# Moments of two layer normalisations: eight small POOL instructions in place of seven on DVE

## The chip, the cores and the metric

The kernel runs on one core of one Trainium2 chip. The metric is the device time of one execution in microseconds (us); the time before is the median of 3 runs, 1347.51 us (1346.36 to 1348.71). Engines are named as in the profile: PE is TensorE, DVE is VectorE, ACT is ScalarE, POOL is GpSimd (the pool engine of the change), SP issues most DMAs.

## The reference, cut to what matters

```
x = layernorm(x + performer_attention(x))     # x is (16, 1024, 256); 16 heads of 16, 64 random features
x = layernorm(x + group_attention(x))         # groups of 16 rows, softmax attention among the 64 groups
def layernorm(x):
    m = mean(x, -1);  v = var(x, -1)
    return (x - m) / sqrt(v + 1e-5)
```

The change concerns `m` and `v` of both normalisations, over rows of 256 numbers.

## The kernel before

The 16384 rows are cut into NC = 32 chunks of 512 rows, four tiles of 128 rows each; two chunks make one batch. A first pass over the chunks (`step1`, up to about 457 us) makes key features and the context sums. The second pass (`step2`) runs 32 + 5 steps, and each step works on several chunks in different stages: queries of chunk c, attention output, residual and first normalisation of chunk d = c - 1, pooling of chunk c - 2, and parts of the second block (`f1` to `f6`) for a batch whose chunks are done. The first seven steps and the last ten are written out; the steps between run in a hardware loop of four steps per round. Every engine has its own program, written out by hand in one fixed order, and waits for the others on semaphores. An engine that waits holds back everything behind it in its own list.

The places around the change:

- `bstats` (L845) makes the statistics of the first normalisation, one `bn_stats` per tile (L848), four per step. `f6stats` (L826, L829) does so for the second, eight tiles per batch: tiles 0 to 3 at the end of an even step, 4 to 7 in the odd step after it. A `bn_stats` row holds two counts, two means and two sums of squared deviations, each over half of the row, so mean and variance have to be put together from them.
- `moments` (L800 to L814) does that on DVE in seven small instructions on 128x4 (first normalisation) or 128x8 numbers (second), with four waits on its own earlier results. It leaves the negative mean and the variance plus epsilon.
- `ln1` (L351) and `ln2` (L358) on POOL then raise the variance to the power -0.5 (L354, L360) and multiply by the negative mean (L356, L362).
- `out_norm` (L383, L385) on POOL writes the second normalisation's result, four tiles at a time; `x1_out` (L573, L578) on ACT writes the first one's, and waits for `ln1` and for `out_norm`, whose source buffer it overwrites.
- `attn_norm` (L388, L390) and `bnorm` (L364, L366) on POOL come next in POOL's list; PE's transposes `f3` (L1196) wait for the first, DVE's `bnorm` (L790) and then PE's `numden` (L1128) for the second. ACT's `bnewton` (L571) stands between the two halves of `x1_out`.

POOL's order at the end of a step is said by these lines:

```
if k.f6 is not None:
    ln2(k.f6)
    ot_free(k.f6)
if k.b:
    ln1(c - 1)
if k.f6 is not None:
    out_norm(k.xf, range(0, 4))
```

`k.f6` holds in odd steps from 5 on. "Odd to even" below means the border between an odd step and the even one after it, where `ln2`, `ln1` and `out_norm` follow each other on POOL; at "even to odd" there is `ln1` alone.

Of the kernel before, what the change touches and what calls it, by code (L numbers as in the profile page):

```python
# [28 lines left out]
ALU = mybir.AluOpType  # L29
# [4 lines left out]
B, S, E = 16, 1024, 256  # L34
# [3 lines left out]
T = CH // P  # L38
# [7 lines left out]
LN_EPS = 1e-5  # L46
# [7 lines left out]
def performer_kernel(nc, x, xt, wq, wk, wv, wvs, wo, proj, cols, rows, fq, fk, fv, fo, consts, out):  # L54
    ctx = ExitStack()
    with ctx:
        def sb(name, shape, dt=F32):
            return ctx.enter_context(nc.sbuf_tensor(name, shape, dt))

        def sem(name):  # L60
            return ctx.enter_context(nc.semaphore(name))
# [29 lines left out]
        mhalf = sb("mhalf", [P, 8])  # L91
        bhl = sb("bhl", [P, 2, P], F32R)
        bst = sb("bst", [P, T, EH, P], F32R)
# [47 lines left out]
        bst6 = sb("bst6", [P, T, 6])  # L141
        mom = sb("mom", [P, T, 2])
        nmean = sb("nmean", [P, T])
        rstd = sb("rstd", [P, T])
# [12 lines left out]
        bst62 = sb("bst62", [P, 8, 6])  # L157
        mom2 = sb("mom2", [P, 8, 2])
        nmean2 = sb("nmean2", [P, 8])
        rstd2 = sb("rstd2", [P, 8])  # L160
# [5 lines left out]
            nst fsc sc1 sc2 xsbd svr svd comb  # L166
            aqp aqH aqsq aqL add amx abr abH abL bwr axr
            kcp kcs kcd k1r k1d k2r k2d
            bdd be bnr bln brc brt bru brm bot byr bz bst bve bve0 brs brs0 bx1 plr pld p2r p2d
            f1r f1q f1d f2r f2m f2s f2e f2t f2n f2a f3r f3d f4r f4d f5r f5d f5l f6r f6z f6st f6ve f6ve0 f6rs f6rs0 f6o gsum""".split()  # L170
        s = {n: sem(n) for n in names}
        x_in = [sem(f"x_in{i}") for i in range(2)]
        x2_in = [sem(f"x2_in{i}") for i in range(2)]
# [9 lines left out]
        def need(eng, name, n):  # L183

            if not isinstance(n, int) or n > 0:
                eng.wait_ge(s[name], n)
# [135 lines left out]
        def _(pl):  # L322
# [19 lines left out]
            def residual(i, par, c):  # L342

                if isinstance(c, int) and c == 0:
# [3 lines left out]
                pl.tensor_tensor(xr[par][:], xs[par][:], bo2[:].unsqueeze(1).to_broadcast([P, T, E]),  # L348
                                 ALU.add).then_inc(s["axr"], 1)

            def ln1(d):  # L351

                pl.wait_ge(s["bve"], d + 1)
                pl.tensor_tensor(rstd[:], rstd[:], mhalf[:, 0:T], ALU.pow).then_inc(s["brs0"], 1)  # L354
                pl.wait_ge(s["brs0"], d + 1)
                pl.tensor_tensor(nmr[:], nmean[:], rstd[:], ALU.mult).then_inc(s["brs"], 1)  # L356

            def ln2(b):  # L358
                pl.wait_ge(s["f6ve"], b + 1)
                pl.tensor_tensor(rstd2[:], rstd2[:], mhalf[:], ALU.pow).then_inc(s["f6rs0"], 1)  # L360
                pl.wait_ge(s["f6rs0"], b + 1)
                pl.tensor_tensor(nmr2[:], nmean2[:], rstd2[:], ALU.mult).then_inc(s["f6rs"], 1)  # L362
# [275 lines left out]
        def _(dve):  # L638
# [156 lines left out]
                dve.tensor_tensor(bhl[:, 1, :], bank[:, TB, 0:P], bhl[:, 0, :].bitcast(F32),  # L795
                                  ALU.subtract).then_inc(s["abL"], 1)

            LN1N, LN2N = T + 5, 8 + 5

            def moments(st, tmp, mean, var, seq, n, done, rounds):  # L800

                dve.tensor_tensor(tmp[:, :, 0], st[:, :, 1], st[:, :, 4], ALU.subtract).then_inc(s[seq], 1)
                dve.tensor_tensor(tmp[:, :, 1], st[:, :, 2], st[:, :, 5], ALU.add).then_inc(s[seq], 1)
                dve.tensor_tensor(mean[:], st[:, :, 1], st[:, :, 4], ALU.add).then_inc(s[seq], 1)
                dve.wait_ge(s[seq], n + 1)
                dve.scalar_tensor_tensor(tmp[:, :, 0], tmp[:, :, 0], 0.25, tmp[:, :, 0], ALU.mult,
                                         ALU.mult).then_inc(s[seq], 1)
                dve.wait_ge(s[seq], n + 3)
                dve.tensor_scalar(mean[:], mean[:], -0.5, None, ALU.mult).then_inc(s[seq], 1)
                dve.wait_ge(s[seq], n + 4)  # L810
                dve.scalar_tensor_tensor(tmp[:, :, 1], tmp[:, :, 1], 1.0 / E, tmp[:, :, 0], ALU.mult,
                                         ALU.add).then_inc(s[done + "0"], 1)
                dve.wait_ge(s[done + "0"], rounds)
                dve.tensor_scalar(var[:], tmp[:, :, 1], LN_EPS, None, ALU.add).then_inc(s[done], 1)  # L814

            def f5(b):
                dve.wait_ge(s["f5d"], b + 1)
                dve.tensor_tensor(og[NG:2 * NG, :], bank[0:NG, MB, 0:E], og[0:NG, :].bitcast(F32),
# [6 lines left out]

            def f6stats(b, buf, tiles):  # L826
                dve.wait_ge(s["f6z"], 4 * b + (tiles[-1] + 2) // 2)
                for t in tiles:
                    dve.bn_stats(bst62[:, t, :], buf[:, t, :]).then_inc(s["f6st"], 1)  # L829
                if tiles[-1] == 7:  # L830
                    dve.wait_ge(s["f6st"], LN2N * b + 8)
                    need(dve, "f6o", 8 * b)
                    moments(bst62, mom2, nmean2, rstd2, "f6st", LN2N * b + 8, "f6ve", b + 1)

            def bz(d, par, n):

# [7 lines left out]

            def bstats(d):  # L845
                dve.wait_ge(s["bz"], 2 * d + 2)
                for t in range(T):
                    dve.bn_stats(bst6[:, t, :], z[:, t, :]).then_inc(s["bst"], 1)  # L848

            def bmoments(d):  # L850
                dve.wait_ge(s["bst"], LN1N * d + T)
                moments(bst6, mom, nmean, rstd, "bst", LN1N * d + T, "bve", d + 1)

            def step2(i, r):
                k = Step(i, r)
                c, d, par = k.c, k.c - 1, k.par
                if k.a:
                    rowmax(c, 0)
                if k.f3 is not None:
                    f2b(k.f3)  # L860
                if k.b:
                    bcheck(d, 0)
                if k.a:
                    rowmax(c, 1)
                    rowmax(c, 2)
                if k.b:
                    bnorm(d, 0)
                if k.a:
                    rowmax(c, 3)
                    bias(c)  # L870
                if k.b:
                    bcheck(d, 1)
                if k.q:
                    query(k.n, k.npar, 0)
                    query(k.n, k.npar, 1)
                if k.b:
                    bnorm(d, 1)
                if k.f3 is not None:
                    f5(k.f3)
                if k.f1 is not None:  # L880
                    f1(k.f1)
                if k.b:
                    bz(d, 1 - par, 0)
                if k.f3 is not None:
                    f6(k.f3, 0, k.xf)
                if k.ctx is not None:
                    k1(k.ctx)
                    k2(k.ctx)
                if k.f3 is not None:
                    f6(k.f3, 1, k.xf)  # L890
                if k.f6 is not None:
                    f6(k.f6, 2, k.xf)
                    f6(k.f6, 3, k.xf)
                    f6stats(k.f6, k.xf, range(4, 6))
                if k.b:
                    bz(d, 1 - par, 1)
                if k.f6 is not None:
                    f6stats(k.f6, k.xf, range(6, 8))
                if k.b:
                    bstats(d)  # L900
                    bmoments(d)
                if k.f1 is not None:
                    f2a(k.f1)
                if k.f3 is not None:
                    f6stats(k.f3, k.xf, range(0, 4))

            run_steps(dve, step2)


# [482 lines left out]
```

## Time and profile before

| | before |
|---|---|
| median of 3 runs | 1347.51 us |
| the profiled execution, its own time | 1347.7 us |
| its span, first to last instruction | 1345.9 us |
| PE busy | 1140.9 us (85%) |
| DVE busy | 873.0 us (65%), 1800 instructions |
| ACT busy | 761.4 us (57%) |
| POOL busy | 417.8 us (31%), 451 instructions |
| chain that ended last, by engine | PE 53%, DVE 22%, issue 12%, POOL 7%, ACT 4% |
| mean granted clock of PE | 0.962 of full speed |

The span is the time between the first and the last instruction of the profiled execution; its own time is 1.8 us longer. A busy share is an average over both passes; what a change costs is read from the place where it lies, that is from the chain of waits and from the order of time there.

### The profile page before, as it was taken

The page shows a single profiled execution, that of the slowest core. Times are in us where ns is not written, and L with a number is a line of the kernel's source. Part 1 is how long each engine was busy: PE and PEld are TensorE (multiplying, and loading weights), DVE is VectorE, ACT ScalarE, POOL GpSimd, SP SyncE. Part 2 cuts the span into 40 slices and gives each one's busy share as a digit, 9 for nine tenths or more (in the row PEclk, how much of TensorE's full clock was granted, in tenths as well). Part 3 has the DMA queues.
Part 4 walks back from the last instruction along what each step waited for, and adds up shares of the span by engine and source line. Part 5 has one row for each costly group of instructions (what it writes and reads, how often), then busy time and mean ns, then how long its engine had stood idle before and what let it go on. Part 6 is the DMA issues. An engine that isn't in the chain of part 4 may idle for free.

```text
span 1345.9 us, 35226 instructions
## 1 busy us (share of the span) xinstructions
PE 1140.9 (85%) x14100; PEld 836.0 (62%) x14100; DVE 873.0 (65%) x1800; ACT 761.4 (57%) x1240; POOL 417.8 (31%) x451
## 2 busy tenths in 40 slices
PE   2999999999999778997988888888888888888762
PEld 2888888888888645565565565565565555555431
DVE  2666766766676435667667767767867766867623
ACT  3766676667667245646555555555655655555520
POOL 3121212112121112324524524524424434434313
PEclk9999999999999889999999999899999999999965
DMA  5423333342433221222142142133133123121001
GB/s 203 143 103 133 118 116 127 107 140 93 140 105 129 95 106 54 64 97 85 58 133 85 53 134 87 53 110 110 53 102 118 53 91 125 57 88 54 7 32 63
DMA packets 59053, 128.58 MB, mean 96 GB/s; under 512 B 4080, under 2 KB 45552, under 8 KB 50816
## 3 DMA queue, kind: packets, MB, share of 16 engines
q1 hardware_dynamic: 58304, 125.79, 27.7%
q0 software_dynamic: 704, 2.17, 0.5%
q8 instruction: 31, 0.51, 0.2%
q14 instruction: 14, 0.11, 0.0%
HBM read 73.42 MB, written 54.53 MB: 95 GB/s over the span
## 4 chain that ended last, share of the span: by engine, by line
PE 53%; DVE 22%; issue 12%; POOL 7%; ACT 4%; DMA 1%; SPq 1%; DVEq 0%; ACTq 0%; POOLq 0%
PE bank L1142 9%; PE bank L925 7%; PE bank L1128 6%; PE bank L998 4%; PE bank L914 4%; PE bank L916 4%; PE bank L915 4%; DVE stab L752 3%; DVE negc L659 3%; DVE bst L848 3%; POOL ef L385 3%; DVE oT L790 2%; DVE bst L829 2%; PE bank L1177 2%; ACT kq L453 2%
## 5 line engine op out<-in xcount | busy, mean ns | idle before, releaser
L925 PE MATMUL bank<-pbH,kq 64*128 64x256 f32 x2048 | 231.6, 300 | 52.8 <-DVE stab L752 47.0
L925 PEld LDWEIGHTS bank<-pbH,kq 64*128 64x128 f32 x2048 | 174.5, 189 | 100.9 <-DVE stab L752 59.1
L549 ACT ACTIVATE e<-bank 128x1024 f32<-128x1024 f32 x128 | 124.1, 1021 | 174.0 <-PE bank L1114 174.0
L474 ACT ACTIVATE ef<-bank,negc 128x1024 f32<-128x1024 f32 x128 | 143.0, 1117 | 74.9 <-DVE negc L659 74.1
L659 DVE TENSOR_REDUCE negc<-bank 128x1 f32<-128x1024 f32 x128 | 150.5, 1218 | 15.3 <-PE bank L925 15.0
L752 DVE TENSOR_REDUCE stab<-bank 128x16 f32<-128x1024 f32 x128 | 152.6, 1213 | 11.8 <-PE bank L925 11.8
L1142 PE MATMUL bank<-wos,oT 128*128 128x256 f32 x512 | 129.9, 399 | 23.7 <-DVE oT L790 23.7
L925 PE MATMUL bank<-pbN,kq 64*128 64x256 f32 x1024 | 146.6, 282 | 0.0
L366 POOL TENSOR_TENSOR vw<-vw 128x512 f32<-128x512 f32 x64 | 81.6, 1275 | 192.2 <-ACT vw L571 192.2
L1142 PEld LDWEIGHTS bank<-wos,oT 128*128 128x128 f32 x512 | 97.6, 198 | 44.7 <-DVE oT L790 31.7
L337 POOL COPY xsum<-xsp 128x2 f32 (+1 forms) x32 | 5.9, 184 | 340.4 <-ACT xHL L446 340.4
L925 PEld LDWEIGHTS bank<-pbN,kq 64*128 64x128 f32 x1024 | 99.7, 190 | 0.0
L354 POOL TENSOR_TENSOR rstd<-rstd,mhalf 128x4 f32<-128x4 f32 x32 | 32.4, 1014 | 205.9 <-DVE rstd L814 205.9
L578 ACT ACTIVATE ef<-ef,nmr,rstd 128x256 f32<-128x256 f32 x128 | 69.3, 589 | 35.3 <-POOL ef L385 22.3
L721 DVE SCALAR_TENSOR_TENSOR kq<-bank,colsb,kq 128x512 fp32r<-128x512 f32 x64 | 48.0, 751 | 57.9 <-ACT kq L502 57.9
L653 DVE SCALAR_TENSOR_TENSOR kq<-bank,colsb,kq 128x512 fp32r<-128x512 f32 x64 | 48.0, 751 | 54.8 <-ACT kq L453 53.8
L841 DVE TENSOR_TENSOR ef<-xr,bank 128x512 f32<-128x512 f32 x64 | 43.8, 684 | 60.2 <-PE bank L1142 60.2
L562 ACT ACTIVATE vw<-bank,ssum 128x512 f32<-128x512 f32 x64 | 44.0, 688 | 68.2 <-PE bank L1128 67.9
L1128 PE MATMUL bank<-e,denS 128*32 128x512 f32 x512 | 72.7, 642 | 11.4 <-DVE oT L790 11.4
L914 PE MATMUL bank<-wvH,xHL 128*128 128x256 f32 x256 | 78.9, 308 | 0.0
L338 POOL TENSOR_TENSOR xHL<-xs,xHL 128x1024 fp32r<-128x1024 f32 x32 | 76.1, 2378 | 0.1
L348 POOL TENSOR_TENSOR xr<-xs,bo 128x1024 f32<-128x1024 f32 x32 | 75.9, 2372 | 0.0
(161 smaller groups left out, 2680.4 us busy)
## 6 DMA issues: line engine op xcount, KB each, us to landing
xsplit<-xHL SPq DMA_DIRECT2D x32, 1024.0 KB, 4.8
xHL<-xsplit SPq DMA_DIRECT2D x32, 1024.0 KB, 4.9
xs<-in_xt SPq DMA_DIRECT2D x32, 512.0 KB, 5.6
xs<-in_x SPq DMA_DIRECT2D x32, 512.0 KB, 5.9
out<-ef SPq DMA_DIRECT2D x16, 1024.0 KB, 9.1
bias_rows<-bhl SPq DMA_DIRECT2D x32, 128.0 KB, 1.7
bst<-bias_rows SPq DMA_DIRECT2D x128, 16.0 KB
wvsum<-in_wvs POOLq DMA_DIRECT2D x1, 512.0 KB, 7.0
```

Source lines behind the costliest of these rows:

```text
L338: pl.tensor_tensor(xL[par].rearrange("p a n -> p (a n)"), xs[par][:].rearrange("p t e -> p (t e)"), xH[par].rearrange("p a n -> p (a n)"). ...
L348: pl.tensor_tensor(xr[par][:], xs[par][:], bo2[:].unsqueeze(1).to_broadcast([P, T, E]), ALU.add).then_inc(s["axr"], 1)
L366: pl.tensor_tensor(nrec[g], nrec[g], rden[g], ALU.mult).then_inc(s["brm"], 1)
L474: act.activation(ef[par][:, t, :].rearrange("p (g e f) -> p e g f", g=EH, e=2), bank[:, b:b + 2, :].rearrange("p e (g f) -> p e g f", g=EH ...
L549: act.activation(e2[g][:, 2 * jj:2 * jj + 2, :], bank[:, 2 * jj:2 * jj + 2, :], ACT.Exp).then_inc(s["be"], 1)
L578: act.activation(dst[:, half * T + t, :], z[:, t, :], ACT.Identity, bias=nmr[:, t:t + 1], scale=rstd[:, t:t + 1]).then_inc(s["bx1"], 1)
L659: dve.tensor_reduce(negc[par][:, t:t + 1], bank[:, b:b + 2, :].rearrange("p e f -> p (e f)"), AX, ALU.max, negate=True).then_inc(s["negd"], 1)
L752: dve.tensor_reduce(stab[:, t].rearrange("p (g w e h) -> p w e g h", w=2, e=2, h=4)[:, 0], bank[:, b:b + 2, :].rearrange("p e (g h m) -> p ...
L914: pe.matmul(dst, wH, vH, start=start, stop=False)
L925: last = pe.matmul(bank[:, b + e, cols_], k_[h_, g, rows_], p_[h_, :], start=n == 0, stop=n == 2)
L1128: last = pe.matmul(bank[32 * j:32 * j + 32, bk, :], m[:, g, 32 * j:32 * j + 32], e2[g][:, j, :], start=True, stop=True)
L1142: last = pe.matmul(bank[:, Y_BANK[n], (t % 2) * E:(t % 2 + 1) * E], oT[:, g, t * P:(t + 1) * P], wos[:, g, :], start=g == 0, stop=g == EH - 1)
```

## The change

`moments` moves from DVE's program to POOL's. DVE only makes the `bn_stats`; `ln1` and `ln2` now wait for these and make mean and variance themselves, in eight instructions instead of seven (POOL squares and halves in separate instructions), with five waits for POOL's own results. `bstats` and `f6stats` get a wait that POOL is done with the statistics before, and `ln1` one that ACT has read the scales before.

```diff
+            def moments(st, tmp, mean, var, half, seq, n):
+
+                pl.tensor_tensor(tmp[:, :, 0], st[:, :, 1], st[:, :, 4], ALU.subtract).then_inc(s[seq], 1)
+                pl.tensor_tensor(tmp[:, :, 1], st[:, :, 2], st[:, :, 5], ALU.add).then_inc(s[seq], 1)
+                pl.tensor_tensor(mean[:], st[:, :, 1], st[:, :, 4], ALU.add).then_inc(s[seq], 1)
+                pl.wait_ge(s[seq], n + 3)
+                pl.tensor_tensor(tmp[:, :, 0], tmp[:, :, 0], half, ALU.mult).then_inc(s[seq], 1)
+                pl.tensor_tensor(mean[:], mean[:], half, ALU.mult).then_inc(s[seq], 1)
+                pl.tensor_scalar(tmp[:, :, 1], tmp[:, :, 1], 1.0 / E, LN_EPS, ALU.mult, ALU.add).then_inc(s[seq], 1)
+                pl.wait_ge(s[seq], n + 4)
+                pl.tensor_tensor(tmp[:, :, 0], tmp[:, :, 0], tmp[:, :, 0], ALU.mult).then_inc(s[seq], 1)
+                pl.wait_ge(s[seq], n + 7)
+                pl.tensor_tensor(var[:], tmp[:, :, 1], tmp[:, :, 0], ALU.add).then_inc(s[seq], 1)
+                pl.wait_ge(s[seq], n + 8)
+
             def ln1(d):
 
-                pl.wait_ge(s["bve"], d + 1)
+                pl.wait_ge(s["bst"], T * (d + 1))
+                need(pl, "bx1", T * d)
+                moments(bst6, mom, nmean, rstd, mhalf[:, 0:T], "bmo", 8 * d)
...
             def ln2(b):
-                pl.wait_ge(s["f6ve"], b + 1)
+                pl.wait_ge(s["f6st"], 8 * (b + 1))
+                moments(bst62, mom2, nmean2, rstd2, mhalf[:], "f6mo", 8 * b)
...
-            def moments(st, tmp, mean, var, seq, n, done, rounds):
...
             def f6stats(b, buf, tiles):
                 dve.wait_ge(s["f6z"], 4 * b + (tiles[-1] + 2) // 2)
+                if tiles[0] == 0:
+                    need(dve, "f6rs", b)
                 for t in tiles:
                     dve.bn_stats(bst62[:, t, :], buf[:, t, :]).then_inc(s["f6st"], 1)
-                if tiles[-1] == 7:
-                    dve.wait_ge(s["f6st"], LN2N * b + 8)
-                    need(dve, "f6o", 8 * b)
-                    moments(bst62, mom2, nmean2, rstd2, "f6st", LN2N * b + 8, "f6ve", b + 1)
...
             def bstats(d):
                 dve.wait_ge(s["bz"], 2 * d + 2)
+                need(dve, "brs", d)
                 for t in range(T):
                     dve.bn_stats(bst6[:, t, :], z[:, t, :]).then_inc(s["bst"], 1)
...
                 if k.b:
                     bstats(d)
-                    bmoments(d)
```

POOL's list at an odd to even border, in the first odd step that has both normalisations (`rstd`, `nmr`, `nmean` are scale, shift and negative mean; `ef` is the buffer of `out_norm`; `wvsum` of `attn_norm`). Before:

```order
L360 TENSOR_TENSOR rstd<-rstd,mhalf 128x8
L362 TENSOR_TENSOR nmr<-nmean,rstd 128x8
L354 TENSOR_TENSOR rstd<-rstd,mhalf 128x4
L356 TENSOR_TENSOR nmr<-nmean,rstd 128x4
L385 ISA
L385 TENSOR_SCALAR ef<-ef,rstd,nmr 128x256 x4
L390 TENSOR_TENSOR wvsum<-wvsum,rs 128x512
```

In the changed kernel, from the start of the same `ln2`:

```order
L353 TENSOR_TENSOR mom<-bst 128x8
L354 TENSOR_TENSOR mom<-bst 128x8
L355 TENSOR_TENSOR nmean<-bst 128x8
L357 TENSOR_TENSOR mom<-mom,mhalf 128x8
L358 TENSOR_TENSOR nmean<-nmean,mhalf 128x8
L359 TENSOR_SCALAR mom<-mom 128x8
L361 TENSOR_TENSOR mom<-mom 128x8
L363 TENSOR_TENSOR rstd<-mom 128x8
L378 TENSOR_TENSOR rstd<-rstd,mhalf 128x8
L380 TENSOR_TENSOR nmr<-nmean,rstd 128x8
L353 TENSOR_TENSOR mom<-bst 128x4
L354 TENSOR_TENSOR mom<-bst 128x4
```

Eight rows now stand ahead of the power of each normalisation; the second set, on 128x4, goes on with the same lines to L363, then L371 and L373 (the power and the product), and only then come the four `out_norm` and `attn_norm`.

DVE's list at the same border before (`mx` is the next thing that DVE does for the second block):

```order
L829 BN_STATS bst<-ef 128x6 x2
L802 TENSOR_TENSOR mom<-bst 128x8
L803 TENSOR_TENSOR mom<-bst 128x8
L804 TENSOR_TENSOR nmean<-bst 128x8
L806 SCALAR_TENSOR_TENSOR mom<-mom 128x8
L809 TENSOR_SCALAR nmean<-nmean 128x8
L811 SCALAR_TENSOR_TENSOR mom<-mom 128x8
L814 TENSOR_SCALAR rstd<-mom 128x8
L848 BN_STATS bst<-ef 128x6 x4
```

The seven rows L802 to L814 go, here and once more behind L848, so that L829, L848 and L769 (`mx`) follow each other without them.

## Rows read from the trace of the kernel before

**Rows 1.** Who waited for whom, whole span: total us, times, longest us.

```profile
ACT ef L578 <- POOL ef L385: 22.3, 14, 1.8
```

**Rows 2.** Chain of waits at one odd to even border: start us, us, what.

```profile
918.04 1.98 POOL ef L385 x4
...
921.99 1.29 POOL vw L366
...
923.31 0.76 DVE oT L790
...
924.19 1.92 PE bank L1128 x16
```

**Rows 3.** POOL in order of time, that border and the next (even to odd).

```profile
914.58 1.65 POOL L360 TENSOR_TENSOR rstd<-rstd,mhalf 128x8 f32<-128x8 f32 x1 [4.98 <-DVE rstd L814]
916.31 0.22 POOL L362 TENSOR_TENSOR nmr<-nmean,rstd 128x8 f32<-128x8 f32 x1
916.75 1.01 POOL L354 TENSOR_TENSOR rstd<-rstd,mhalf 128x4 f32<-128x4 f32 x1 [0.22 <-DVE rstd L814]
917.84 0.20 POOL L356 TENSOR_TENSOR nmr<-nmean,rstd 128x4 f32<-128x4 f32 x1
918.01 2.16 POOL L385 TENSOR_SCALAR ef<-ef,rstd,nmr 128x256 f32<-128x256 f32 x4
920.14 1.04 POOL L390 TENSOR_TENSOR wvsum<-wvsum,rs 128x512 f32<-128x512 f32 x1
...
943.19 1.02 POOL L354 TENSOR_TENSOR rstd<-rstd,mhalf 128x4 f32<-128x4 f32 x1 [11.80 <-DVE rstd L814]
```

**Rows 4.** DVE in order of time, the same two borders.

```profile
912.78 0.74 DVE L829 BATCH_NORM_STATS2 bst<-ef 128x6 f32<-128x256 f32 x2
...
914.33 0.17 DVE L814 TENSOR_SCALAR rstd<-mom 128x8 f32<-128x8 f32 x1
...
940.86 1.41 DVE L848 BATCH_NORM_STATS2 bst<-ef 128x6 f32<-128x256 f32 x4
```

**Rows 5.** Groups by line and shape: busy us, mean ns | idle before.

```profile
L356 POOL TENSOR_TENSOR nmr<-nmean,rstd 128x4 f32<-128x4 f32 x32 | 6.5, 202 | 2.5
L337 POOL COPY xsum<-xsp 128x2 f32 x30 | 5.5, 184 | 319.0 <-ACT xHL L446 319.0
...
L332 POOL MEMSET mhalf<- 128x8 f32 x1 | 0.1, 94 | 0.0
...
L803 DVE TENSOR_TENSOR mom<-bst 128x4 f32<-128x4 f32 x32 | 5.0, 157 | 0.0
```

**Rows 6.** ACT in order of time, the even to odd border.

```profile
944.60 1.09 ACT L578 ACTIVATE ef<-ef,nmr,rstd 128x256 f32<-128x256 f32 x2
946.24 0.72 ACT L571 ACTIVATE vw<-vw,twocol 128x512 f32<-128x512 f32 x1 [0.54 <-DVE vw L783]
```

**Rows 7.** Chain of waits over the whole span, four of its `out_norm` pieces.

```profile
609.87 2.17 POOL ef L385 x4
...
814.82 1.98 POOL ef L385 x4
...
865.56 1.99 POOL ef L385 x4
...
1274.09 2.15 POOL ef L385 x4
```

**Rows 8.** PE in order of time: transposes `f3` at a usual border and at the last.

```profile
921.24 0.66 PE L1196 MATMUL bank<-ident,wvsum 128*128 128x128 f32 x4 [1.09 <-POOL wvsum L390]
...
1277.29 0.90 PE L1196 MATMUL bank<-ident,wvsum 128*128 128x128 f32 x4 [5.05 <-POOL wvsum L390]
```

**Rows 9.** Stretches: length us, PE busy us (instructions), granted clock, DMA share, GB/s.

```profile
868.00:875.00 7.00, 6.24 (x40) 0.52 0.00 0
914.00:927.00 13.00, 9.74 (x127) 1.00 0.00 0
...
1277.00:1285.00 8.00, 6.24 (x30) 0.57 0.32 108
```

More of the change, by code:

```diff
@@ L168, in performer_kernel @@
             kcp kcs kcd k1r k1d k2r k2d
-            bdd be bnr bln brc brt bru brm bot byr bz bst bve bve0 brs brs0 bx1 plr pld p2r p2d
-            f1r f1q f1d f2r f2m f2s f2e f2t f2n f2a f3r f3d f4r f4d f5r f5d f5l f6r f6z f6st f6ve f6ve0 f6rs f6rs0 f6o gsum""".split()
+            bdd be bnr bln brc brt bru brm bot byr bz bst bmo brs brs0 bx1 plr pld p2r p2d
+            f1r f1q f1d f2r f2m f2s f2e f2t f2n f2a f3r f3d f4r f4d f5r f5d f5l f6r f6z f6st f6mo f6rs f6rs0 f6o gsum""".split()
         s = {n: sem(n) for n in names}
@@ L796, in bias @@
                                   ALU.subtract).then_inc(s["abL"], 1)
-            LN1N, LN2N = T + 5, 8 + 5
-            def moments(st, tmp, mean, var, seq, n, done, rounds):
[L802 to L814, printed above, removed]
             def f5(b):
@@ L846, in bstats @@
                 dve.wait_ge(s["bz"], 2 * d + 2)
+                need(dve, "brs", d)
                 for t in range(T):
                     dve.bn_stats(bst6[:, t, :], z[:, t, :]).then_inc(s["bst"], 1)
-            def bmoments(d):
-                dve.wait_ge(s["bst"], LN1N * d + T)
-                moments(bst6, mom, nmean, rstd, "bst", LN1N * d + T, "bve", d + 1)
             def step2(i, r):
```

## The prediction

> **What bounds the kernel now.** I read the shares by engine first: POOL is busy for under a third of the span, DVE for two thirds, so by shares alone the change looks free. The chain of waits says otherwise. In the second pass it goes, at every odd to even border, through POOL: the statistics, the two powers, `out_norm`, then `bnorm` on POOL, `bnorm` on DVE and `numden` on PE [rows 2]. The list of waits tells how often: ACT stood still for `out_norm` 14 times, 22.3 us in all [rows 1], and ACT's `bnewton`, behind half of `x1_out`, releases POOL's `bnorm`. PE's `f3` also waited for POOL there, 1.09 us for `attn_norm` [rows 8]. So at these 14 borders POOL is the slowest link, and what is added ahead of `out_norm` on POOL moves all that follows. One batch (two steps) takes 50.74 us when nothing disturbs it (814.82 to 865.56), and 51.09 on the mean of the 13 between 609.87 and 1274.09 [rows 7].
>
> **The price of one set on POOL.** No row shows these eight instructions, so they are built from the nearest ones. The product L356 is the same kind on the same shape: 202 ns for 128x4, 0.22 us for 128x8 (L362). A wait of POOL for its own result costs 0.08 us (L354 ends at 917.76, L356 starts at 917.84), and without a wait the next instruction starts 0.17 us after the one before (L356 at 917.84, L385 at 918.01) [rows 3, 5]. The set has four levels that wait for each other (difference, half, square, sum), the last one's wait being that of the power: 4 x (0.20 + 0.08) = 1.13. The two other instructions of the first level start first, 2 x 0.17 = 0.34. The square stands in the queue behind two more products: it could start 0.28 after the half, and starts 3 x 0.17 = 0.51 after it, 0.23 more. Sum 1.70 us for a set of four; with 0.22 for 0.20, about 1.80 for a set of eight. From below, the POOL copy of 184 ns in place of the product, with its starts 0.14 apart (an estimate in the proportion of L356's), gives 1.49, and the memset of 94 ns, if its starts cost almost nothing, 4 x (0.09 + 0.08) + 0.07 = 0.77 [rows 5]. From above, all eight one after the other with a wait each: 8 x 0.28 = 2.26, or 2.37 for eight columns. I take 1.70 and 1.80, since L356 is the same operation on the same tiles. DVE's instruction of that shape takes 157 ns [rows 5], so POOL is a quarter dearer per instruction, not more.
>
> The Trainium skill, page "GPSIMD Engine Reference", section "4.1 Engine selection", says that elementwise work belongs on VectorE and that GPSIMD is about twice as slow for two inputs. Twice the 157 to 170 ns of DVE would be 0.33 each, a set of 2.7 us built in the same way, and a time near 1445 by the sum below; the measured 202 ns speaks against that on tiles this small, and the row decides.
>
> **Odd to even, 14 times.** Before, the eight-column statistics end at 913.52 (912.78 + 0.74) and the power starts at 914.58: 1.06 us for DVE's set with the hand-over [rows 3, 4]. The hand-over alone is 0.08 (L814 ends at 914.50). After: 0.08 + 1.80, so the power starts 0.82 late. DVE's own set is off its path, and the four-column statistics are ready before POOL asks for them; but `ln1` stands behind `ln2`, and its eight instructions come between L362 and L354, where only a gap of 0.22 stood. That gap stays, as `ot_free` waits there; 1.70 are added. Together `out_norm` ends 0.82 + 1.70 = 2.52 us late. `attn_norm`, `f3`, `x1_out`, `bnewton`, `bnorm` and `numden` wait for it in this order, and nothing on the way has slack: from 918.04 to 924.19 POOL, ACT, POOL, DVE and PE hand on to each other [rows 2, 3]. DVE's gain there, its two sets, buys nothing, because what PE needs next of DVE waits for POOL. +2.52.
>
> **Even to odd.** Only `ln1`. The statistics end at 942.27, the power started at 943.19, and will start at 942.27 + 0.08 + 1.70 = 944.05, 0.86 late [rows 3, 4]. ACT's `x1_out` had started at 944.60 without a wait; it will start near 945.41. Its first two tiles take 1.09, so `bnewton` comes at about 946.45 where it came at 946.24, waiting for DVE then [rows 6]: +0.2. DVE's own set of 0.84 us (942.27 to 943.11, the hand-over taken off) is saved here, but ACT and POOL now end later than it.
>
> **Added waits.** DVE's new waits (`brs`, `f6rs`) are for POOL work of one step earlier, about 25 us back, and `bx1` on POOL for ACT work as old: nothing. DMAs are not moved, and no queue but POOL's and DVE's changes.
>
> **The clock.** PE now gets a longer stall. Its third query unit starts a little earlier, `f3` 2.5 later, so the 1.09 us wait [rows 8] becomes some 4.5 us. The nearest row is the last border, where `f3` waited 5.05 us and the granted clock then was 0.57 on the mean of 8 us, that is, mostly at 1.2 instead of 2.4 GHz; at the usual border it stayed at 1.00 [rows 8, 9]. It fell once at a usual one, after 868: 0.52 over 7 us, and that batch took 918.04 - 865.56 = 52.48, or 1.74 more than an undisturbed one [rows 2, 7, 9]. So the clock costs between the 0.35 per batch of today (51.09 - 50.74) and 1.74. I take 1.2: it falls nearly each time, but part of the slow stretch lies in the stall itself.
>
> The Trainium skill, page "TensorE: Matmul & The Clock Gate", Part 1, says that "the default state is throttled, and activity releases the throttle". By that rule every one of the 14 stalls brings a fall, which gives my forecast; by today's rate it would be the second case below, 1388. The 5.05 us row agrees with the rule.
>
> **Sum.** A batch: 50.74 + 2.52 + 0.2 + 1.2 = 54.66, which is 3.57 over the 51.09 of today; 14 x 3.57 = 50.0. In the last steps one `ln1` and two `ln2` stand alone on the path: 0.86 + 2 x 0.82 = 2.5. Together 52.5 us on the profiled execution's own 1347.7, which is 0.2 above the median: 1400 us, 3.9% slower.
>
> **Rivals.**
> - *Same lateness, clock as today.* 50.74 + 2.52 + 0.2 + 0.35 = 53.81, times 14, with the tail: 1388. For it: 13 of 14 borders kept the clock. Against: none but the last had so long a stall.
> - *POOL runs the eight one by one.* Sets of 2.26 and 2.37: odd to even 1.39 + 2.26 = 3.65, even to odd 0.76, a batch 56.35, tail 4.2: 1425. For it: seven of eight pieces feed a semaphore. Against: L385 starting before L356 ends.
> - *Starts as cheap as a memset's.* Sets of 0.77: odd to even -0.21 + 0.77 = +0.56, even to odd a gain of perhaps 0.4 of DVE's 0.84: 14 x 0.16, about 1350, no change that can be measured (0.2% either way is what can be told).
> - *Faster: DVE is the bound and POOL has room.* DVE's rows of moments do lie in the chain, before the next row maxima. If the eight overlapped so well that a set took 0.38 (seven starts of 0.04 and one length of 0.10), the border would gain 0.22 and the even one 0.4: 14 x 0.62 and 1.7 in the tail less, 1337. It decides from where two sets together cost less than the 0.98 that DVE's one costs now. Against: the levels wait for each other.
>
> **How the numbers follow.** Forecast 1400 with 0.68 (own range 1390 to 1410), clock as today 0.17, one by one 0.08, cheap starts 0.04, faster 0.03. Slower than 0.2%: 0.68 + 0.17 + 0.08 = 0.93; within: 0.04; faster: 0.03. Low end: sets of 1.49, no loss at the even border, clock as today, 14 x 2.0 + 1.9: 1377. High end: sets of 2.0 (3.02 and 0.5 at the borders) and 1.74 for the clock, 56.0 a batch and 3.2 in the tail: 1420. Outside lie the last three cases and some of the edges, under 2 in 10.
>
> **What would show it.** Right: on POOL 1.8 us between the last L831 and the start of L378, 1.7 ahead of L371; ACT's waits for `out_norm` up from 22 to about 60 us (2.5 more each, and some of DVE's gain); DVE busy some 53 us less (48 sets of seven at 0.16) and POOL some 78 more (48 sets of eight at 0.20); batches 54 to 55 us apart; the granted clock down at most odd to even borders. Wrong: sets under 1.0 us; PE's `f3` not later than today against the start of the even step; or a batch near 53.8 with the clock at 1.00, which leaves the lateness and drops the clock term.

## The result and the profile after

The changed kernel is slower: 1421.8 us (median of 4 runs, 1416.89 to 1422.4) against 1348.06 us of the kernel before beside it, a ratio of 1.0541 (95% interval 1.0515 to 1.0567), 73.7 us more. That is 21.2 us more than the 52.5 us that were forecast.

| | before | after |
|---|---|---|
| the profiled execution, its own time | 1347.7 us | 1421.27 us |
| its span | 1345.9 us | 1419.4 us |
| PE busy | 1140.9 us (85%) | 1178.0 us (83%) |
| DVE busy | 873.0 us (65%) | 839.7 us (59%) |
| POOL busy | 417.8 us (31%) | 488.6 us (34%) |
| mean granted clock of PE | 0.962 | 0.922 |
| mean batch (13 batches, power of `ln2` to the next) | 51.10 us | 56.36 us |

In the changed kernel `moments` is L353 to L363, the powers are L371 (`ln1`) and L378 (`ln2`), `out_norm` L403, `attn_norm` L408, POOL's `bnorm` L384, `x1_out` L596, DVE's `oT` L808, `f3` L1190, `numden` L1122.

The shares by engine and the chain that ended last, from the page of the changed kernel:

```profile
PE 1178.0 (83%) x14100; PEld 856.1 (60%) x14100; DVE 839.7 (59%) x1464; ACT 758.0 (53%) x1240; POOL 488.6 (34%) x835
...
PE 35%; issue 30%; POOL 20%; DVE 8%; ACT 4%; DMA 1%; POOLq 1%; SPq 0%; ACTq 0%; DVEq 0%
```

DVE lost 336 instructions and 33.3 us, POOL gained 384 and 70.8. POOL's share of its time hardly rose, to 34%, but its share of the chain went from 7% to 20%, and DVE's fell from 22% to 8%. These shares of the chain are rough: "issue" went from 12% to 30%, and from 964.08 to 976.21, for example, the chain stays on POOL as "issue" while POOL only waits for DVE's next statistics. What the change costs is therefore read from the waits and from the order of time. The list of waits of the changed kernel (us in total, times, longest) shows who stands still for POOL:

```profile
PE bank L1190 <- POOL wvsum L408: 78.5, 16, 7.8
...
DVE oT L808 <- POOL vw L384: 72.0, 32, 6.4
ACT ef L596 <- POOL ef L403: 70.0, 14, 5.2
```

The last row answers to [rows 1]: 22.3 us became 70.0, with the same 14 waits. POOL at one odd to even border, in order of time (answers to [rows 3]):

```profile
943.11 0.21 POOL L353 TENSOR_TENSOR mom<-bst 128x8 f32<-128x8 f32 x1 [4.01 <-DVE bst L831]
943.28 0.21 POOL L354 TENSOR_TENSOR mom<-bst 128x8 f32<-128x8 f32 x1
943.45 0.21 POOL L355 TENSOR_TENSOR nmean<-bst 128x8 f32<-128x8 f32 x1
943.74 0.20 POOL L357 TENSOR_TENSOR mom<-mom,mhalf 128x8 f32<-128x8 f32 x1
943.90 0.20 POOL L358 TENSOR_TENSOR nmean<-nmean,mhalf 128x8 f32<-128x8 f32 x1
944.19 0.20 POOL L359 TENSOR_SCALAR mom<-mom 128x8 f32<-128x8 f32 x1
944.48 0.20 POOL L361 TENSOR_TENSOR mom<-mom 128x8 f32<-128x8 f32 x1
944.75 0.20 POOL L363 TENSOR_TENSOR rstd<-mom 128x8 f32<-128x8 f32 x1
945.03 1.65 POOL L378 TENSOR_TENSOR rstd<-rstd,mhalf 128x8 f32<-128x8 f32 x1
946.76 0.20 POOL L380 TENSOR_TENSOR nmr<-nmean,rstd 128x8 f32<-128x8 f32 x1
947.25 0.20 POOL L353 TENSOR_TENSOR mom<-bst 128x4 f32<-128x4 f32 x1 [0.29 <-POOL nmr L380]
...
949.11 1.01 POOL L371 TENSOR_TENSOR rstd<-rstd,mhalf 128x4 f32<-128x4 f32 x1
...
950.38 2.17 POOL L403 TENSOR_SCALAR ef<-ef,rstd,nmr 128x256 f32<-128x256 f32 x4
```

The set of eight columns takes 1.92 us (943.11 to 945.03), the one of four 1.86 (947.25 to 949.11). The statistics end at 943.04, `out_norm` at 952.55: 9.51 us, where before it was 6.65 (913.52 to 920.17) [rows 3, 4]. So `out_norm` ends 2.86 us later against its statistics. DVE and PE at that border, in order of time (answers to [rows 4, 8]):

```profile
942.29 0.75 DVE L831 BATCH_NORM_STATS2 bst<-ef 128x6 f32<-128x256 f32 x2
...
955.66 0.75 DVE L808 SCALAR_TENSOR_TENSOR oT<-bank,ssum,vw 128x512 f32<-128x512 f32 x1 [4.14 <-POOL vw L384]
```

```profile
953.60 1.12 PE L1190 MATMUL bank<-ident,wvsum 128*128 128x128 f32 x4 [4.75 <-POOL wvsum L408]
...
957.07 1.93 PE L1122 MATMUL bank<-e,denS 128*32 128x512 f32 x8
958.78 1.24 PE L1122 MATMUL bank<-e,ctxS 128*32 128x512 f32 x8
```

In the kernel before, the same `oT` waited 0.49 us:

```profile
923.31 0.75 DVE L790 SCALAR_TENSOR_TENSOR oT<-bank,ssum,vw 128x512 f32<-128x512 f32 x1 [0.49 <-POOL vw L366]
```

DVE, which got rid of its small work, now stands still for 4.14 us: what it saved went into the wait. PE waits 4.75 us instead of 1.09, and works at half speed behind it: the four transposes take 1.12 us, not 0.66. The granted clock says so, in four stretches of the changed kernel, the first two at this border (columns: stretch, its length, busy us and instructions of PE, PEld, DVE, ACT and POOL, granted clock, DMA share, GB/s):

```profile
953.00:957.00 4.00, 3.40 (x24) 2.46 (x28) 1.34 (x2) 2.74 (x6) 3.19 (x3) 0.50 0.00 0
957.00:960.00 3.00, 3.00 (x28) 0.87 (x24) 0.56 (x1) 0.38 (x1) 3.00 (x5) 0.64 0.00 0
...
812.00:816.00 4.00, 3.55 (x24) 0.96 (x28) 1.45 (x2) 0.37 (x1) 1.85 (x1) 0.57 0.00 0
631.00:635.00 4.00, 4.00 (x16) 3.41 (x15) 0.85 (x2) 0.86 (x1) 0.00 (x0) 0.57 0.72 255
```

0.50 is 1.2 instead of 2.4 GHz. The last two rows lie at no border of that kind: the clock fell there too. At 631 PE was busy for the whole of the stretch, but it had idled just ahead of it, 1.22 us before 626.30 and 0.68 us before 630.57:

```profile
626.30 1.99 PE L1136 MATMUL bank<-wos,oT 128*128 128x256 f32 x8 [1.22 <-DVE oT L808]
...
630.57 0.61 PE L1220 MATMUL bank<-epscol,ctxS 128*128 128x1 f32 x4 [0.68 <-DVE denS L757]
```

Over the 13 batches from 600 us on, the kernel before has 5 falls and 20 us at half clock, and the changed one 24 falls and 126 us: one of 6.7 to 6.8 us at each of the 13 odd to even borders, and 11 of 3.4 us elsewhere. Those 11 lie in two places. Seven begin 17 to 18 us behind the start of `f3`, right behind the waits just shown, and four some 30 us behind it, where PE had waited three times or so for DVE or ACT, 0.4 to 0.8 us each. Four of the five falls of the kernel before lie in one place, 26 us behind `f3`, behind two such waits of 0.8 to 0.9 us. The counts of falls for the other kernels below are read over the same 13 batches.

### The profile page after: what moved, and what is told of

Read it like the earlier page. It is cut to its first block, busy times and chain, and to the rows that moved or that the text cites. A ratio compares the mean times of both kernels' runs of the same rounds, so it can differ in the third digit from the quotient of the medians.

```text
span 1419.4 us, 35347 instructions
## 1 busy us (share of the span) xinstructions
PE 1178.0 (83%) x14100; PEld 856.1 (60%) x14100; DVE 839.7 (59%) x1464; ACT 758.0 (53%) x1240; POOL 488.6 (34%) x835
## 4 chain that ended last, share of the span: by engine, by line
PE 35%; issue 30%; POOL 20%; DVE 8%; ACT 4%; DMA 1%; POOLq 1%; SPq 0%; ACTq 0%; DVEq 0%
PE bank L919 6%; POOL ef L403 5%; PE bank L992 4%; PE bank L1122 3%; PE bank L908 3%; PE bank L910 3%; PE bank L909 3%; DVE negc L677 3%; PE bank L1136 3%; POOL rstd L371 2%; POOL xr L348 2%; PE bank L1171 2%; POOL rstd L378 2%; POOL vw L384 2%; ACT kq L471 1%
## 5 line engine op out<-in xcount | busy, mean ns | idle before, releaser
L919 PE MATMUL bank<-pbH,kq 64*128 64x256 f32 x2048 | 236.6, 305 | 38.5 <-DVE stab L770 32.7
L919 PEld LDWEIGHTS bank<-pbH,kq 64*128 64x128 f32 x2048 | 178.1, 193 | 88.5 <-DVE stab L770 43.0
L770 DVE TENSOR_REDUCE stab<-bank 128x16 f32<-128x1024 f32 x128 | 153.3, 1218 | 33.3 <-PE bank L919 33.3
L1136 PE MATMUL bank<-wos,oT 128*128 128x256 f32 x512 | 138.5, 419 | 22.8 <-DVE oT L808 22.8
L384 POOL TENSOR_TENSOR vw<-vw 128x512 f32<-128x512 f32 x64 | 81.5, 1274 | 197.4 <-ACT vw L589 197.4
L1136 PEld LDWEIGHTS bank<-wos,oT 128*128 128x128 f32 x512 | 104.0, 211 | 46.4 <-DVE oT L808 31.2
L596 ACT ACTIVATE ef<-ef,nmr,rstd 128x256 f32<-128x256 f32 x128 | 69.3, 589 | 99.0 <-POOL ef L403 70.0
L353 POOL TENSOR_TENSOR mom<-bst 128x4 f32<-128x4 f32 (+1 forms) x48 | 9.9, 206 | 285.6 <-DVE bst L847 197.1
L808 DVE SCALAR_TENSOR_TENSOR oT<-bank,ssum,vw 128x512 f32<-128x512 f32 x64 | 47.8, 747 | 72.0 <-POOL vw L384 72.0
L1122 PE MATMUL bank<-e,denS 128*32 128x512 f32 x512 | 80.0, 702 | 9.3 <-DVE oT L808 9.2
L1190 PE MATMUL bank<-ident,wvsum 128*128 128x128 f32 x64 | 17.4, 425 | 78.5 <-POOL wvsum L408 78.5
```

The source lines that it names most:

```text
L384: pl.tensor_tensor(nrec[g], nrec[g], rden[g], ALU.mult).then_inc(s["brm"], 1)
L596: act.activation(dst[:, half * T + t, :], z[:, t, :], ACT.Identity, bias=nmr[:, t:t + 1], scale=rstd[:, t:t + 1]).then_inc(s["bx1"], 1)
L770: dve.tensor_reduce(stab[:, t].rearrange("p (g w e h) -> p w e g h", w=2, e=2, h=4)[:, 0], bank[:, b:b + 2, :].rearrange("p e (g h m) -> p ...
L919: last = pe.matmul(bank[:, b + e, cols_], k_[h_, g, rows_], p_[h_, :], start=n == 0, stop=n == 2)
L1122: last = pe.matmul(bank[32 * j:32 * j + 32, bk, :], m[:, g, 32 * j:32 * j + 32], e2[g][:, j, :], start=True, stop=True)
L1136: last = pe.matmul(bank[:, Y_BANK[n], (t % 2) * E:(t % 2 + 1) * E], oT[:, g, t * P:(t + 1) * P], wos[:, g, :], start=g == 0, stop=g == EH - 1)
```

## The experiments

**Theory.** The lateness of POOL lengthens PE's stall, the stall brings falls of the clock, and these cost 2.4 us per batch: 56.36 less the 50.74 of an undisturbed batch, the 2.86 above and 0.35 at the even to odd border leaves 2.41. (The 0.35 is DVE's `oT`: it starts 6.11 us after the statistics in the kernel before, 942.27 to 948.38, and 6.46 after them in the changed one, 976.16 to 982.62; on the median of eleven such borders the difference is 0.27.) **Rival.** The lateness is passed on at more than its length without the clock, or DVE and POOL together cost more than their rows show. The telling number is a batch with the lateness and without a fall: 50.74 + 2.86 + 0.35 = 53.95.

### e1, e5, e10: matmuls that nobody uses, in PE's stall

e1 puts 18, e5 nine matmuls of 128x256 ahead of `f3` in the changed kernel; e10 puts four of 128x512.

```diff
+            def fill(b):
+                pe.wait_ge(s["f2s"], b + 1)
+                for _ in range(9):
+                    pe.matmul(bank[:, MB, 0:E], ident[:], wos[:, 0, :], start=True, stop=True)
...
                 if k.f3 is not None:
+                    fill(k.f3)
                     f3(k.f3)
```

> The changed kernel with 18 extra matmuls (128x256, about 3.9 us at 2.4 GHz) ahead of the transposes f3, in PE's stall at the odd to even border; their result is overwritten by f3. Clock theory: what the batch takes above 53.95 us (the undisturbed 50.74 with the measured 2.86 and 0.35 of lateness) is PE at half clock after the stall; kept busy, the clock stays up at the border, and a batch falls from 56.4 to about 54.3 us: 1392 us. Rival, other waits: the clock costs no more than the 1.2 us of the forecast, a batch stays above 55.2: 1405 us or more. Rival, no clock effect at all: 1421 us or slower, by the extra matmuls.

> As e1, with 9 extra matmuls instead of 18: one took 0.44 us in e1, so 18 outlasted the stall by 3.1 us, and 9 (4.0 us) fit into its 4.75. Clock theory: with the clock up at the border a batch goes from 56.4 to about 54.3 us, 1396 us. Rival, other waits than the clock: 1421 us still; the forecast's size of the clock (1.2): 1405 us.

> The changed kernel with four filler matmuls of 128x512 ahead of f3 in place of nine of 128x256: near the same 4 us of work in PE's stall at each odd to even border, in 4 instructions instead of 9. Theory (the stall brings the falls): few falls, batches of 53.95 and a time near 1348 + 14 x (53.95 - 51.09) + 2.5 = 1390, or near 1400 if an issue stop of 2 us comes every second batch as in e6. Rival (the falls come from elsewhere, the nine fillers having won 10 us by their alignment alone): 20 falls or more and 1415 to 1422.

e1 gave 1441.65 us, ratio 1.0703 (1.067 to 1.0735): the 18 took 8.0 us, 0.44 each, and not the 3.9 that were expected (one shows as two records), and let `f3` start 3.1 us after `attn_norm` had ended. The clock stayed up for the most part (6 falls), but with the matmuls themselves on the path the time tells nothing. e5 fits the stall: 1411.51 us (1403 to 1416), 1.0457 (1.0422 to 1.0491), with 9 falls and 34.1 us at half clock. e10: 1411.6 us, 1.0485 (1.0464 to 1.0505), 10 falls, 37.5 us. Both are faster than the changed kernel, and neither reached the 1390 (e10) or 1396 us (e5) of the theory. PE in e10, at one border and at the end of a round of the hardware loop:

```profile
863.38 0.39 PE L919 MATMUL bank<-pbH,kq 64*128 64x256 f32 x2 [2.71 <-issue]
...
891.50 3.70 PE L1188 MATMUL bank<-wos,ident 128*128 128x512 f32 x8
...
896.39 0.65 PE L1195 MATMUL bank<-ident,wvsum 128*128 128x128 f32 x4 [1.19 <-POOL wvsum L408]
```

and the granted clock around that border, with the start of two powers of `ln2` in e10:

```profile
890.00:898.00 8.00, 6.16 (x36) 3.39 (x36) 4.25 (x6) 2.94 (x7) 6.71 (x16) 1.00 0.00 0
```

```profile
887.76 1.65 POOL L378 TENSOR_TENSOR rstd<-rstd,mhalf 128x8 f32<-128x8 f32 x1
...
941.72 1.65 POOL L378 TENSOR_TENSOR rstd<-rstd,mhalf 128x8 f32<-128x8 f32 x1
```

Here `f3` still waits for POOL to the end, so the lateness is whole, but PE works until 1.19 us before; the clock is 1.00, and the batch from 887.76 to 941.72 takes 53.96. Five of e10's batches lie between 53.78 and 54.01, and three of e5's between 53.78 and 53.96: the 53.95 of the theory. The other batches contain one of two things. In the first twelve batches a fall elsewhere adds 1.4 to 1.8 us. And behind the last `numden` of a round, PE stood on "issue", that is, for nothing that the profile shows, for 2.7 to 3.2 us in four of e10's rounds and 1.9 to 2.4 in five of e5's. Between 600 and 1340 us no such stop over 0.8 us is in the kernel before, in the changed one or in e2, e3, e4, e7, e8 and e9, whose lists for PE are not longer; e1, e5, e6, e10 and e11 have it; it came with the added matmuls, and hid what they won. The twelve batches of e10 from 609 to 1276 sum to 667.0 us, 19.6 above 12 times 53.95: the three with only a fall lie 1.4, 1.7 and 1.7 us above it, the four with a stop 2.5, 3.6, 4.3 and 4.7, and the other five within 0.2 of it.

The profile shows what goes with the stop: the queue that brings instructions, q8, from the pages of the changed kernel and of e5 (packets, MB, share of 16 engines):

```profile
q8 instruction: 31, 0.51, 0.1%
...
q8 instruction: 77, 1.26, 0.4%
```

From 735 to 1230 us this queue moves nothing in the eight kernels without added matmuls on PE, and 32 to 43 packets of 16 KB in the five with them. At the start of each of the 24 stops one of these packets is on its way, and in the one round of e10 without a stop (near 1087) none starts between 1069 and 1194. As only PE's list was made longer, the reading that fits is that its instructions are loaded anew in a round, and that PE stands still until they are there.

### e2, e9, e6: the lateness alone

The kernel before, with ten (e2) or five (e9) products on POOL that wait for each other, ahead of `ln2`'s power; DVE keeps its moments. e6 is e2 with seven matmuls in PE's stall.

```diff
                 pl.wait_ge(s["f6ve"], b + 1)
+                for n in range(10):
+                    need(pl, "late", 10 * b + n)
+                    pl.tensor_tensor(scr[:], scr[:], mhalf[:], ALU.mult).then_inc(s["late"], 1)
+                pl.wait_ge(s["late"], 10 * b + 10)
```

> The kernel before, all moments on DVE, with ten extra products on POOL, each waiting for the one before (10 x 0.28 = 2.8 us), ahead of the power in ln2: lateness at the odd to even border alone, about as in the changed kernel, nothing at the even border, no relief of DVE. Theory, POOL's lateness and the clock are all and DVE's relief is worth nothing: a batch of 50.74 + 2.8 + 2.4 = 55.9 us, and 1420 us. Rival, DVE's relief was worth 0.5 us per batch in the changed kernel: 1428 us or more. Rival, lateness without the clock: 53.9 us per batch, 1392 us.

> The kernel before with five waiting POOL products (1.4 us) ahead of ln2's power instead of ten: attn_norm and out_norm 1.4 us later at each odd to even border, f3's wait 1.09 + 1.4 = 2.5 us. Undisturbed batch 50.74 + 1.4 = 52.14. Theory (PE's stall brings the falls of the clock, 2 us a batch with ten products): between no clock cost, 14 x (52.14 - 51.09) = 15 us, 1363, and the full one of 2.0, 14 x 3.05 = 43 us, 1391; if the cost grows in proportion to the added stall, near 1.0 a batch, 1377 and some 12 falls. Rival (the lateness costs more than its length without the clock, 2.4 times as e2 gave 63 for 28 less the even border): the granted clock as before, 5 falls, and a time near 1381 nonetheless.

> e2 (all moments on DVE, 2.8 us of extra products on POOL) with 7 extra matmuls (3.1 us) in PE's stall. Clock theory: 50.74 + 2.8 + 0.35 = 53.9 us per batch, 1392 us instead of 1411.5. Rival, no clock effect: 1411 us or slower.

e2: 1411.5 us, 1.0468 (1.0446 to 1.049), 19 falls, between the 1420 of the theory and the 1392 without a cost of the clock. e9: 1394.61 us, 1.0363 (1.0343 to 1.0382), 26 falls and 116 us at half clock, where the change has 24 and 126. e6: 1400.67 us, 1.0385 (1.0367 to 1.0404), two falls, and the stop on "issue" (1.9 to 2.4 us) in five rounds. POOL of e6, the powers of `ln2` at the two ends of a batch without a fall or a stop:

```profile
773.50 1.65 POOL L365 TENSOR_TENSOR rstd<-rstd,mhalf 128x8 f32<-128x8 f32 x1
827.17 1.65 POOL L365 TENSOR_TENSOR rstd<-rstd,mhalf 128x8 f32<-128x8 f32 x1
```

53.67 us, and so in every second batch from 773 on: 50.74 + 2.8 to 2.9 for the ten products. The first twelve batches of e2 take 55.46 on the mean, so the falls cost e2 1.8 us a batch, and nothing of the change but the lateness was in that kernel. In e2 PE's `f3` stands for 4.00 us. e9 has half of the lateness. PE in e9 at two borders, and the granted clock behind the second:

```profile
940.56 0.66 PE L1201 MATMUL bank<-ident,wvsum 128*128 128x128 f32 x4 [2.62 <-POOL wvsum L395]
...
994.84 1.11 PE L1201 MATMUL bank<-ident,wvsum 128*128 128x128 f32 x4 [2.61 <-POOL wvsum L395]
```

```profile
992.00:999.00 7.00, 4.39 (x32) 2.68 (x34) 4.84 (x6) 3.55 (x7) 6.19 (x7) 0.55 0.00 0
...
958.00:962.00 4.00, 4.00 (x18) 2.78 (x22) 1.38 (x3) 0.38 (x1) 0.00 (x0) 0.57 0.58 206
```

A stall of 2.6 us brought a fall at every border already, and a second one 17 to 21 us later. The mean of e9's first twelve batches is 54.63. The wait of `f3` grew by 1.5 us (2.62 less 1.09), so an undisturbed batch would take 50.74 + 1.5 = 52.2, and the falls cost 2.4. The cost of the clock did not grow in proportion: with 1.5 us of lateness it was as large as with the whole change, the case that was expected at 1377 failed, and the end named 1391 was the near one.

### e3, e4: one normalisation alone

e3 makes the moments of the second normalisation on POOL and leaves the first's on DVE; e4 the reverse.

```diff
             def ln1(d):
-                pl.wait_ge(s["bst"], T * (d + 1))
-                need(pl, "bx1", T * d)
-                moments(bst6, mom, nmean, rstd, mhalf[:, 0:T], "bmo", 8 * d)
+                pl.wait_ge(s["bve"], d + 1)
...
                     bstats(d)
+                    bmoments(d)
```

> Only the second normalisation's moments on POOL, the first one's on DVE as before. The power of ln2 starts 0.99 us late, ln1 follows without a set of its own, the even border is as before: 50.74 + 0.99 = 51.73 us per batch undisturbed. Clock theory with a fall at each border: 2.4 more, 1393 us; with the forecast's 1.2, 1376 us; clock as in the kernel before (0.35), 1364 us.

> Only the first normalisation's moments on POOL, the second one's on DVE as before. The border gets 1.9 us between the two powers, the even border 0.35: 53.0 us per batch undisturbed. Clock theory with a fall at each border: 55.4 us per batch, 1409 us; clock as in the kernel before: 1381 us. If the two halves simply add up, e3 and e4 together give the 73.7 us of the change.

e3: 1377.63 us, 1.0211 (1.0192 to 1.023). e4: 1401.36 us (1393.5 to 1409.6), 1.0372 (1.0312 to 1.0431). The lateness adds up by their own rows: from the statistics to the end of `out_norm` it takes 7.62 us in e3 and 8.61 in e4 where it took 6.65 before (medians of eleven borders), 0.97 and 1.96 us more, 2.93 together, and 2.88 in the change. Whether the clock's part adds up stays open. The two differences to 1348, 30 and 53 us, sum to 83 where the whole change costs 74; but e4's executions lie at 1409.6, 1408.7, 1394.0 and 1393.5, and with the lower pair the sum is 76. The granted clock was 0.927 to 0.928 in the upper pair and 0.936 to 0.937 in the lower, so two executions of the same kernel lie 15 us apart, the longer with the lower clock. The mean batch is 53.31 in e3's profile and 55.75 in e4's (the execution of 1409.6), so there the falls cost 1.6 and 2.8 us a batch, with `f3` waiting 2.85 and 3.85 us. Beside the 1.8 of e2 (4.00 us), the 2.4 of e9 (2.62) and the 2.4 of the change (4.75), the cost does not follow the length of the wait.

### e7, e8, e11: how much is to be won

e7 leaves mean and variance of both normalisations out (scale and shift are constants). e8 does the whole work, with the second normalisation's moments on POOL in two sets of four columns, each made where POOL had nothing to do, POOL's `bnorm` ahead of `out_norm` of tiles 4 to 7, `out_norm` of tiles 0 to 3 ahead of `ln1`, and the first normalisation's moments back on DVE. e11 is e8 with two unused matmuls ahead of `f3` and two ahead of the first `y` of a step. POOL's order in e8 against the changed kernel:

```diff
                 if k.ot is not None:
-                    out_norm(k.xo, range(4, 8))
+                    ln2(k.ot, 1)
+                if k.f6 is not None:
+                    ln2(k.f6, 0)
+                if k.f6 is not None:
+                    ot_free(k.f6)
+                if k.ot is not None:
+                    pl.wait_ge(s["f6rs"], 2 * k.ot + 2)
                 if k.b:
                     bnorm(c - 1, 1)
+                if k.ot is not None:
+                    out_norm(k.xo, range(4, 8))
                 if k.next_ctx is not None:
                     context(k.next_ctx)
                 if k.f6 is not None:
-                    ln2(k.f6)
-                    ot_free(k.f6)
+                    out_norm(k.xf, range(0, 4))
                 if k.b:
                     ln1(c - 1)
-                if k.f6 is not None:
-                    out_norm(k.xf, range(0, 4))
```

> Leaves mean and variance out: neither DVE nor POOL makes the moments, the powers work on stale numbers. It shows what DVE's relief is worth when POOL does not pay for it. Theory, POOL's end of the border sets the batch: both powers and out_norm come 1.0 us earlier, the even border gains 0.3: 14 x -1.3 - 2.5, 1327 us. Rival, DVE is the bound: its 1.8 us of moments per batch and more come back whole, 1320 us or less. Rival, PE is the bound: 1345 us.

> The second normalisation's moments on POOL, but in two halves of four tiles at places where POOL waits anyhow (tiles 0 to 3 after the residual of the odd step, tiles 4 to 7 after that of the even step), with out_norm of tiles 0 to 3 ahead of ln1; the first one's moments on DVE as before. Theory, what counts is what stands ahead of ACT's x1_out and of bnorm at the border: both sets of ln2, its power and out_norm leave that chain, then DVE's row maxima end last, 1.3 us earlier: 14 x -1.3 and some 2 in the tail, 1328 us, faster than the kernel before. Rival, POOL's sum of work decides, not its place: as slow as e3 or slower, 1378 us. Rival, another wait takes the place: 1348 us.

> e8 with two filler matmuls ahead of f3 and two ahead of the first y of each step, in PE's waits of about 1 and 1.2 us there. Theory (a wait of PE of about 1 us ahead of y brings the fall of 3.4 us that e8 shows in most batches at y, 1.5 us each): falls gone, batches of 49.5, about 1325. Rival (the falls in e8 don't come from these waits): 10 falls as in e8 and 1338 to 1345, or slower where the fillers outlast the waits.

e7: 1341.2 us, 0.9939 (0.9923 to 0.9955), where 1327 was expected. Three of its batches hold no fall and take 49.5 to 49.6 us, 1.2 less than before, but nine others take 51.1 to 51.9, with 13 falls in the kernel. So even without the moments the kernel wins no more than 0.6%. e8: 1341.22 us (12 runs, 1333.4 to 1347.3), 0.9943 (0.9922 to 0.9964), where 1328 was expected: 0.6% faster than the kernel before, the lowest median of the complete kernels here. POOL of e8, the set of one half:

```profile
1101.90 0.21 POOL L353 TENSOR_TENSOR mom<-bst 128x4 f32<-128x4 f32 x1
...
1103.78 1.02 POOL L378 TENSOR_TENSOR rstd<-rstd,mhalf 128x4 f32<-128x4 f32 x1
1104.87 0.20 POOL L380 TENSOR_TENSOR nmr<-nmean,rstd 128x4 f32<-128x4 f32 x1
1106.31 1.28 POOL L384 TENSOR_TENSOR vw<-vw 128x512 f32<-128x512 f32 x1 [1.23 <-ACT vw L594]
```

The set costs the same 1.88 us as in the change (1101.90 to 1103.78), but the next thing on POOL, `bnorm`, waits for ACT all the same, 1.23 us after the product. The same instructions on the same engine are covered there, and lie on the path in the change. What the new place of `out_norm` and `bnorm` adds to that was not run by itself. e8's batches without a fall take 49.1 to 49.6 us; most take 51.0 to 51.2, with one fall of 3.4 us at the `y` matmuls:

```profile
781.28 3.41 PE L1165 MATMUL bank<-wos,oT 128*128 128x256 f32 x8
```

They take 1.89 us without it. e11 was meant to keep this 1.5 us: 1344.46 us, 0.997 (0.9953 to 0.9986), no better than e8. Between 800 and 1254 no fall was left, but an undisturbed batch took 50.4, a whole microsecond of added matmuls more, and every second one had the stop on "issue" (1.9 to 2.5 us, five times). The expected 1325 was missed.

## Why the prediction was right or wrong

- **What bounds the kernel: right.** POOL was the slowest link at 14 borders though it was busy for 31%, and DVE's relief bought nothing there: `oT` waits 4.14 us for POOL instead of 0.49, and the undisturbed batches of e5 and e10 take the 53.95 us that POOL's lateness alone gives. `f3` was forecast to wait some 4.5 us and waited 4.75. The rival by which DVE is the bound, 1337, fell.
- **The price of a set: a little low.** 1.80 and 1.70 were forecast, 1.92 and 1.86 measured. The 0.20 us per instruction was right, also the waits of 0.08. The Trainium skill, page "GPSIMD Engine Reference", section "4.1 Engine selection", calls GPSIMD about twice as slow for two inputs; the row of 128x4 says 0.20 to 0.21 against DVE's 157 ns [rows 5], and the row decided rightly. Missed was that L359, a TENSOR_SCALAR behind a product, and L361 behind it start 0.09 us after the end of the one before (944.10 to 944.19, 944.39 to 944.48), where the forecast let L359 overlap. The set has four waits for POOL's own results, the last of them ahead of the power, and not five.
- **Odd to even: right in kind, 2.86 instead of 2.52.** 0.93 instead of 0.82 from the first set, 1.86 instead of 1.70 from the second, and 0.07 from a gap that grew from 0.22 to 0.29.
- **Even to odd: 0.35 instead of 0.2.** The statistics end at 976.16, L371 starts at 978.12, 1.96 later where it was 0.92 [rows 3, 4]; ACT's `x1_out` waits 1.05 us there for POOL and its `bnewton` starts 4.37 us after the statistics, before 3.97 (942.27 to 946.24) [rows 6]. The forecast let that wait end 0.2 us earlier, with a set of 1.70 instead of 1.88 (976.24 to 978.12).
- **The clock: the step that failed.** The prediction took 1.2 us a batch with bounds of 0.35 and 1.74; measured are 2.4, above the upper bound. It was built on one fall per border at the price of the one after 868 [rows 9], less a part that would lie in the stall. That fall did come, 13 times of 13, and cost 1.5 us: the three batches of the change that hold no other take 55.4 to 55.5, against 53.95. What the sum put at nothing are falls in other places. The eleven of them added 12.0 us to the 13 batches, 0.9 a batch and 1.1 a fall; together with the 1.5 this is the 2.4. They were visible in the kernel before, where four of five falls were of that kind and cost 1.0 to 1.1 us each (batches of 51.7 to 51.9). Up to 1275 there are ten of them in the change, and with matmuls in the stall two in e6, but still eight in e5 and nine in e10, some behind the stops on "issue". By the Trainium skill, page "TensorE: Matmul & The Clock Gate", Part 1, the throttled state is the default and activity releases it; the 13 borders of the change and all of e9's agree, with the 1.09 us stall of before (one fall in 13) on the other side.
- **The rivals.** "Clock as today" (1388) is out by the rows of the clock; what spoke for it was also less than it said, as 12 of the 14 borders kept the clock and not 13 (it fell at 868 and at the last one). "One by one" (1425) is out by the sets: its number lies near the measured time, but the sets took 1.9 and not 2.3, so it was near for a wrong reason. What spoke for it was misread too: all eight instructions, not seven, count up a semaphore.
- **The sum, term by term.** Batches: 14 times 3.57 were forecast, 50.0 us; measured were 5.26 times 13 and 4.4 in the fourteenth, 72.8. Of the 22.8 more, 14 x (2.86 + 0.35 - 2.72) = 6.9 are POOL's sets, and the rest, 16, the clock. The tail cost 1.1 instead of 2.5. The measured 1421.8 lies above the forecast's high end of 1420 too, which had 1.74 for the clock and sets longer than the measured ones.
- **What was named as a sign.** ACT's waits for `out_norm` reached 70.0 us for about 60, POOL's added busy time 70.8 for 78. DVE's fell by 33 and not 53: the forecast summed whole durations, but small instructions of DVE that don't wait for each other overlap (in the kernel before L802, L803 and L804 start at 942.30, 942.38 and 942.45 and take 0.16 to 0.17 us each), so 336 of them cost 99 ns each and not 157.

What stays open: why the falls away from the borders come when they come. Behind the wait of 0.68 us for `denS` one came in 7 of the 13 batches of the change, in all 13 of e9 and in none of the kernel before, which has the same wait; they were fewer where the stall was filled in e6 and more with the shorter stall of e9, and no run separates the place from the time since the last fall. For the stop on "issue", the rows of the instruction queue name the load; a run with the same matmuls in place of others, so that the list is no longer, was not made.

## What to carry to other kernels

Look at what stands ahead of a wait on the engine that receives the work, and not at its busy share: three sets of eight instructions of 0.2 us per batch, on an engine that is idle for two thirds, cost 3.2 us of every 51 and, by the clock, 2.0 more than the 0.35 of before, and the two sets of the second normalisation in gaps cost nothing that can be seen (e8). When PE's stall grows at a place that repeats, reckon with the clock's cost as a whole and not in proportion, and count falls in all places: 1.5 us of lateness per batch (e9) cost as much in clock as the 3.2 of the change. Filling the stall with unused matmuls keeps the clock there, but here the longer list went with a stop of 1.9 to 3.5 us in most rounds of the loop, so the way out is to take the work off the path.

## What the runs showed of the hardware

- A stall of PE of 2.6 us at the border (e9) went with as much loss to the granted clock, some 2.4 us a batch, as one of 4.75 us (the change); stalls of 2.85 (e3) and 4.00 us (e2) went with 1.6 and 1.8, and one of 1.09 us with 0.35.
- A TENSOR_SCALAR of POOL behind a TENSOR_TENSOR started 0.08 to 0.10 us after its end without waiting for it (48 of 48 in the changed kernel), while two TENSOR_TENSORs start 0.16 to 0.17 us apart at 0.20 us each.
- An unused 128x256 matmul in fp32 cost 0.44 us of PE (it counts as two records), one of 128x512 0.92 (3.70 us for four).
- With matmuls added to the loop's body PE stopped 1.9 to 3.5 us without a releaser where a round of the loop ends, in every kernel that had them, and in none without. Each stop began while a 16 KB packet of the instruction queue was on its way; without the added matmuls no such packet moved from 735 to 1230 us.
